# Mamba rounds of an audio tower: two residual sums made by TensorE with an identity product, and a new order of the round

### What is the reference?

```python
def _mamba(x, in_w, conv_w, conv_b, xproj_w, dtproj_w, dtproj_b, A_log, D_skip, out_w):
    xz = x @ in_w.T
    xin, z = jnp.split(xz, 2, axis=-1)
    xp = jnp.pad(xin, ((0, 0), (CONV - 1, 0), (0, 0)))
    xc = jax.nn.silu(conv_b + sum((conv_w[:, k] * xp[:, k:k + Ls, :] for k in range(CONV))))
    dbl = xc @ xproj_w.T
    ...
    dt = jax.nn.softplus(dtr @ dtproj_w.T + dtproj_b)
    dA = jnp.exp(dt[..., None] * A)
    dBx = dt[..., None] * Bs[:, :, None, :] * xc[..., None]
    def step(h, inp):
        dA_t, dBx_t, C_t = inp
        h = dA_t * h + dBx_t
        return (h, jnp.einsum('bds,bs->bd', h, C_t))
    ...
    y = (jnp.swapaxes(ys, 0, 1) + D_skip * xc) * jax.nn.silu(z)
    return y @ out_w.T

for d in range(5):
    x = _mamba(_ln(x, ...), ...) + x          # first residual sum
    h = _ln(x, ln2_g[d], ln2_b[d])
    h = jax.nn.gelu(h @ mlp_w1[d].T + mlp_b1[d], approximate=False)
    x = h @ mlp_w2[d].T + mlp_b2[d] + x       # second residual sum
```

### What was edited?

Both residual sums leave DVE. PE opens the accumulation of the output projection with an identity product of the group's x, and that of the second MLP product with one of `resid`; ACT copies the first result to `resid` and writes the second, with the bias b2, back to x. The slots of many pieces change, the states fed by POOL are 5 and 11 in place of 6 and 10, POOL's lead is 5 in place of 4, and the mean-centring product of round j+2 waits for `o_gl` in place of `o_x2`.

```diff
@@ -399,10 +399,10 @@
         LP, Y, BB, DBP, L0 = LNB, 1, 3, 4, 6
         db = ps[:, DBP:DBP + 2, :].rearrange("p k n -> p (k n)")[:, 0:2 * N]
         BC_ROW = 32
-        PSET = (6, 10)
+        PSET = (5, 11)
         NP = len(PSET)
         ORD = [n - sum(p < n for p in PSET) for n in range(STATES + 1)]
-        P_LEAD = 4
+        P_LEAD = 5
         prep = ssm
         pin = prep("pin", [P, LAYERS, 2 * P])
         pcw = prep("pcw", [P, LAYERS, 2 * TAPS])
@@ -461,10 +461,13 @@
 
 
 
-        SLOT = dict(conv=(0, 1, 6), gates=7.5, in_z=7.5, xproj=8.5, rows=8.5, rest=10, mid=11.5, low=13, dtproj=9.5,
-                    softplus=(10, 10.5, 11), dt=12.5, u=12,
-                    ahead_c=12.5, ahead_sq=13, ahead_v=13.5, ahead_rs=14, ahead_xh=14.5, ahead_xn=15, ahead_conv=15.5,
-                    y=3, out=3.5, x=4, c=4.5, sq=5, v=5.5, rs=6, xh=6.5, mlp1=(7.5, 8), mlp2=10.5, x2=12)
+        SLOT = dict(conv=(0, 0.5, 6.0), gates=7.5, in_z=7.5, xproj=8.5, rows=9.0, rest=7, mid=9.5, low=8, dtproj=9.5,
+                    softplus=(9.5, 10.0, 10.5), dt=12.5, u=12, ahead_c=12.5, ahead_sq=13.0, ahead_v=13.0,
+                    ahead_rs=13.0, ahead_xh=14.5, ahead_xn=15.0, ahead_conv=15.5, y=3, out=3.0, x=4, c=3.5, sq=4.5,
+                    v=5.0, rs=7.0, xh=6.5, mlp1=(7.5, 8), mlp2=10.0, x2=13.0)
+
+        def xgroup(j):
+            return xs[:, j % G, :] if isinstance(j, int) else xs[:, bass.ds(j % G, 1), :].squeeze(1)
 
         def mamba_rounds(eng, body, post):
 
@@ -878,7 +881,7 @@
                 if not (isinstance(j, int) and j == 0):
                     pe.wait_ge(p_dt.sem, p_dt.at(j - 1))
                 if not (isinstance(j, int) and j < 2):
-                    pe.wait_ge(o_x2.sem, o_x2.at(j - 3))
+                    pe.wait_ge(o_gl.sem, o_gl.at(j - 3))
                 nc.tensor.matmul(bank(L0), cent_w[:], xgroup(j), start=True, stop=True).then_inc(p_stat.sem, 1)
 
             def pre_var(j):
@@ -949,8 +952,9 @@
             def post_out(j):
                 pe.wait_ge(o_x2.sem, o_x2.at(j - 1))
                 pe.wait_ge(o_y.sem, o_y.at(j))
+                nc.tensor.matmul(bank(LP), ident[:], xgroup(j), start=True, stop=False)
                 for i in range(2):
-                    mm = nc.tensor.matmul(bank(LP), ow("out_w", P * i, P), yv[:, i, :], start=(i == 0), stop=(i == 1))
+                    mm = nc.tensor.matmul(bank(LP), ow("out_w", P * i, P), yv[:, i, :], start=False, stop=(i == 1))
                 mm.then_inc(o_out.sem, 1)
 
             def post_center(j):
@@ -972,12 +976,10 @@
 
             def post_mlp2(j):
                 pe.wait_ge(o_gl.sem, o_gl.at(j))
+                nc.tensor.matmul(bank(LP), ident[:], resid[:], start=True, stop=False)
                 for i in range(2):
-                    mm = nc.tensor.matmul(bank(LP), ow("w2", P * i, P), gl[:, i, :], start=(i == 0), stop=(i == 1))
+                    mm = nc.tensor.matmul(bank(LP), ow("w2", P * i, P), gl[:, i, :], start=False, stop=(i == 1))
                 mm.then_inc(o_m2.sem, 1)
-
-            def xgroup(j):
-                return xs[:, j % G, :] if isinstance(j, int) else xs[:, bass.ds(j % G, 1), :].squeeze(1)
 
             def pe_round(j, par, has_ahead, has_pre, has_post):
                 def beside(at):
@@ -1443,6 +1445,14 @@
                         dt[:, par, i, :].rearrange("p (b t) -> p b t", b=GB)[:, :, 1:T], ACT.Exp, scale=scale)
                 a.then_inc(s_da.sem, 1)
 
+            def post_x(j):
+                act.wait_ge(o_out.sem, o_out.at(j))
+                nc.scalar.copy(resid[:], bank(LP)).then_inc(o_x.sem, 1)
+
+            def post_x2(j):
+                act.wait_ge(o_m2.sem, o_m2.at(j))
+                nc.scalar.activation(xgroup(j), bank(LP), ACT.Identity, bias=ow("b2")).then_inc(o_x2.sem, 1)
+
             def post_square(j):
                 act.wait_ge(o_stat.sem, o_stat.at(j, 1))
                 nc.scalar.activation(sq2[:], bank(LP), ACT.Square).then_inc(o_root.sem, 1)
@@ -1484,8 +1494,12 @@
                         if at == SLOT["ahead_xn"]:
                             pre_affine(j + 2)
                     if has_post:
+                        if at == SLOT["x"]:
+                            post_x(j - 1)
                         if at == SLOT["sq"]:
                             post_square(j - 1)
+                        if at == SLOT["x2"]:
+                            post_x2(j - 1)
                         if at == SLOT["rs"]:
                             post_rstd(j - 1)
                     if at == SLOT["gates"]:
@@ -1512,10 +1526,12 @@
                     beside(n + 0.5)
 
             def act_post(j, par):
+                post_x(j)
                 post_square(j)
                 post_rstd(j)
                 post_affine(j)
                 post_gelu(j)
+                post_x2(j)
                 nc.scalar.preload_act_table_set("natural_log_exp_and_others")
 
             act.wait_ge(a_neg.sem, 2)
@@ -1999,20 +2012,11 @@
                 dve.wait_ge(s_skip.sem, s_skip.at(j))
                 nc.vector.tensor_tensor(yv[:], sz[:, par, :, :], ps[:, Y:Y + 2, 0:N], ALU.mult).then_inc(o_y.sem, 1)
 
-            def post_x(j):
-                dve.wait_ge(o_out.sem, o_out.at(j))
-                nc.vector.tensor_tensor(resid[:], xgroup(j), bank(LP), ALU.add).then_inc(o_x.sem, 1)
-
             def post_normalised(j):
                 dve.wait_ge(o_root.sem, o_root.at(j, 4))
                 if not (isinstance(j, int) and j == 0):
                     dve.wait_ge(o_xn.sem, o_xn.at(j - 1))
                 nc.vector.tensor_tensor(xh2[:], cn2[:], bank(LP), ALU.mult).then_inc(o_xh.sem, 1)
-
-            def post_x2(j):
-                dve.wait_ge(o_m2.sem, o_m2.at(j))
-                nc.vector.scalar_tensor_tensor(xgroup(j), bank(LP), ow("b2"), resid[:], ALU.add, ALU.add)\
-                    .then_inc(o_x2.sem, 1)
 
             def dve_round(j, par, has_ahead, has_pre, has_post):
                 def beside(at):
@@ -2022,12 +2026,8 @@
                     if has_post:
                         if at == SLOT["y"]:
                             post_y(j - 1, 1 - par)
-                        if at == SLOT["x"]:
-                            post_x(j - 1)
                         if at == SLOT["xh"]:
                             post_normalised(j - 1)
-                        if at == SLOT["x2"]:
-                            post_x2(j - 1)
                     if has_ahead:
                         if at == SLOT["ahead_xh"]:
                             pre_normalised(j + 2)
@@ -2041,9 +2041,7 @@
 
             def dve_post(j, par):
                 post_y(j, par)
-                post_x(j)
                 post_normalised(j)
-                post_x2(j)
 
             pre_normalised(0)
             pre_dt(0, 0)
```

### What does the profiler show before the change?

The page is one execution under the profiler, slowest core; times in us unless marked ns, Lnnn a source line. Parts: engine busy times, 40 slices in busy tenths (PEclk is TensorE's granted clock), DMA queues, the critical chain, the costliest instruction groups (busy, mean ns, idle before and its releaser), DMA issues.

```text
span 3496.1 us, 36775 instructions
## 1 busy us (share of the span) xinstructions
PE 2847.0 (81%) x8744; PEld 1455.9 (42%) x8744; DVE 2751.9 (79%) x2888; ACT 1898.0 (54%) x3518; POOL 2005.6 (57%) x916
## 2 busy tenths in 40 slices
PE   4788658888888888888888888888888876888875
PEld 2566323333333333333333333333333332777654
DVE  2655649989989898989989898998989896445356
ACT  2554446565665656565665656566565653444322
POOL 0000028787878878787877878787787883000022
PEclk8887679999999999999999999999999998777688
DMA  9000112222332323332223222223322333000012
GB/s 268 0 0 0 36 34 74 76 75 75 85 84 72 77 71 87 77 79 78 72 78 85 77 75 75 77 70 91 80 73 75 76 78 107 4 7 6 7 37 66
DMA packets 130536, 232.61 MB, mean 67 GB/s; under 512 B 16932, under 2 KB 121369, under 8 KB 129764
## 3 DMA queue, kind: packets, MB, share of 16 engines
q10 hardware_dynamic: 105600, 180.95, 20.0%
q1 hardware_dynamic: 22038, 46.21, 4.3%
q0 software_dynamic: 2752, 4.04, 0.4%
HBM read 202.18 MB, written 29.46 MB: 66 GB/s over the span
## 4 chain that ended last, share of the span: by engine, by line
PE 48%; DVE 21%; ACT 14%; issue 13%; ACTq 2%; DMA 1%; DVEq 1%; POOL 0%; SPq 0%; POOLq 0%
PE ps L939 13%; DVE arena L1992 6%; DVE ps L1981 6%; PE ps L895 6%; ACT arena L1441 3%; PE ps L903 2%; PE ps L1100 2%; PE ps L921 2%; PE ps L930 2%; PE ps L953 2%; PE ps L946 2%; PE ps L976 2%; PE ps L1088 2%; DVE arena L2000 1%; ACT L1500 1%
## 5 line engine op out<-in xcount | busy, mean ns | idle before, releaser
L1651 POOL TENSOR_TENSOR arena<-arena 128x968 f32<-128x968 f32 x640 | 1589.0, 2491 | 502.3 <-DVE arena L1992 489.6
L1992 DVE TENSOR_TENSOR_SCAN arena<-arena,ps 128x968 f32<-128x968 f32 x560 | 1214.6, 2169 | 43.3 <-DVE ps L1981 29.7
L939 PE MATMUL ps<-arena,ident 128*128 128x484 f32 x2560 | 1148.2, 571 | 42.6 <-DVE arena L2000 41.5
L1441 ACT ACTIVATE arena<-arena,nega 128x480 f32<-128x480 f32 x1280 | 810.3, 685 | 480.8 <-DVE arena L1992 471.1
L1981 DVE TENSOR_TENSOR ps<-arena,ps 128x968 f32<-128x968 f32 x560 | 654.7, 1169 | 156.6 <-PE ps L930 140.3
L939 PEld LDWEIGHTS ps<-arena,ident 128*128 128x128 f32 x2560 | 472.6, 190 | 446.2 <-issue 379.2
L930 PE MATMUL ps<-arena,sel 128*128 128x484 bf16 x560 | 209.8, 375 | 189.4 <-DVE ps L1981 189.4
L895 PE MATMUL ps<-arena,wk 128*128 128x484 f32 x640 | 290.0, 576 | 5.8 <-ACT arena L1364 5.8
L930 PEld LDWEIGHTS ps<-arena,sel 128*128 128x128 bf16 x560 | 53.8, 96 | 517.2 <-DVE ps L1981 484.0
L1672 POOL DMA_INDIRECT s_rows<-arena x32 | 34.3, 1071 | 372.0 <-DVE arena L2184 364.7
L1610 POOL PARTITION_ALL_REDUCE arena<-arena x1 | 0.4, 380 | 387.1 <-DVE arena L1914 387.1
(11 more groups left out here) (323 smaller groups left out, 4032.9 us busy)
## 6 DMA issues: line engine op xcount, KB each, us to landing
arena<-bc_rows ACTq DMA_DIRECT2D x720, 242.0 KB, 3.3
s_rows<-xs SPq DMA_DIRECT2D x1, 17424.0 KB, 48.4
arena<-w_dram SPq DMA_DIRECT2D x2, 2048.0 KB, 10.5
wp<-layers_dram SPq DMA_DIRECT2D x5, 518.0 KB, 4.1
wo<-layers_dram SPq DMA_DIRECT2D x5, 514.5 KB, 4.4
wk_rows<-arena SPq DMA_DIRECT2D x10, 256.0 KB, 2.0
wk<-wk_rows SPq DMA_DIRECT2D x5, 512.0 KB, 5.6
arena<-moe_rows_dram SPq DMA_DIRECT2D x1, 2560.0 KB, 18.3
```

The lines of the kernel that those rows point to most:

```text
L939: mm = nc.tensor.matmul(bank(Y + i), ident[:], gq[:, n % DB, i, :], start=(n == 0), stop=False)
L1441: a = nc.scalar.activation(dA[:, n % DB, i, :].rearrange("p (b t) -> p b t", b=GB)[:, :, 1:T], dt[:, par, i, :].rearrange("p (b t) -> p b ...
L1651: nc.gpsimd.tensor_tensor(gq[:, n % DB, :, :], hs[:, n % DB, :, :], cb[:, n % DB:n % DB + 1, :].to_broadcast([P, 2, N]), ALU.mult)\
L1992: nc.vector.tensor_tensor_scan(hs[:, n % DB, :, :].rearrange("p i t -> p (i t)"), dA[:, n % DB, :, :].rearrange("p i t -> p (i t)"), pdb.r ...
```

### How fast was the old version?

| | us |
|---|---|
| median of 3 runs | 3503.59 (3496.1 to 3512.85) |
| profiled execution, time | 3497.97 |
| profiled execution, span | 3496.1 |
| PE busy | 2847.0 (81%) |
| DVE busy | 2751.9 (79%) |
| ACT busy | 1898.0 (54%) |
| POOL busy | 2005.6 (57%) |

### What happened to the run time?

Faster: a run takes 3.8% less time than it did.

The changed kernel takes 3370.28 us (median of 4 runs, 3357.57 to 3389.43), against 3503.84 us for the kernel before in the same comparison: ratio 0.9623, 95% interval 0.9571 to 0.9674. That is 134 us, or 3.3 us in each of 40 rounds. The profiled execution has a span of 3368.8 us, 127.3 us less than the one before. The stretch from the first round to the last takes 121 us of these 127 (2369.6 and 2248.6 us for 39 rounds, from one dt operation on DVE to the next).

What follows compares the result with a forecast made beforehand. The 40 rounds set the time, with DVE's serial scan chain fed by PE in program order. Savings of 1.37 + 0.5 + 0.4 = 2.3 us in 39 rounds, about 88 us, gave 3,416 us, range 3,365 to 3,490.

Steps and rivals of the forecast that it cites:

- the term for the order: Order of PE's products in each round: 0.4 us of DVE's 3.6 us wait for the row broadcast would go.
- the term for the sums: The two sums leaving DVE: 1.37 us a round, and with them the 0.5 us wait before the first one.
- the wait for the rows: DVE waits 3.6 us a round for the row broadcast PE issues behind other products; 0.4 us was expected to go.
- the moved output projection: Projection runs before the first state sum, so ACT's eviction hides behind that sum; part of the ground for the 0.4 us.
- the two sums off DVE: Sums of 716 and 658 ns leave DVE, 1.37 us a round, plus 0.5 us waiting for the output projection.
- The way to the other side: PE keeps 8.8 us of gaps and gains 1.7 us: rounds of 61.9 us or more, near 3,545 us; slower 0.12.
- The risks named: Against the gain: POOL's wait after state 7 and ACT's two waits at state 13; both just fit.
- POOL's early wait for the next round's rows: POOL now waits for the next round's rows after state 7; followed, it just fits.
- The two ACT waits at state 13: ACT waits twice in a row at state 13; followed, it just fits.

### Why was the prediction right, and which term was too small?

**The main cause.** Before, PE issued the row of B for state 12 behind the dt projection, a state sum and the second MLP product, and DVE, which sets the pace, stood still 3.3 us in every round. With POOL feeding states 5 and 11 in place of 6 and 10 state 11 needs no row, and the row of state 12 is issued ahead of the last two. The kernel before with only this put in, and POOL's lead of 5 that came with it, took 3415.8 us against 3504.8, which is 2.6% of the total 3.8%; DVE's waits for rows fell from 82.0 us to 5.5 in a stretch of 1,400 us. The changed kernel with only this taken out took 3482.8 us. Moving the MLP product alone behind the row, in the kernel before, cut the longest wait from 3.3 to 1.7 us and the time from 3507.6 to 3469.9 us. No run separates the lead from the states.

**Right: direction, and where to look.** The forecast was 3,416 us (3,365 to 3,490) on the ground that the scan on DVE is a serial chain fed by PE. The time is 3370.3 us, inside the range near its lower end. 2.3 us a round were forecast; 3.3 were measured by the launch times, 3.1 by the rounds of the two traces. That the total still fell inside the range is in part luck: the term for the order was far too small and the term for the sums too large, and the two errors worked against each other.

**Mis-sized: the wait for the rows.** The forecast said that 0.4 us of the 3.6 us wait would go. In fact 3.2 us went, from 3.57 to 0.39, and 1.3 us came back as new waits: 0.87 us for POOL and 0.43 us for ACT. Net that is 1.9 us, not 0.4. The average of 3.6 us a round hid that nearly all of it is one wait at one state, which the change of the two states takes away whole. The forecast had named the pair of states, as slack for PE just after its extra work. It didn't see that the wait stood at state 12, or that the row of this state would be issued one state earlier, and it gave no reason for the size of 0.4.

**Wrong ground: the moved output projection.** The forecast put the gain of the order in part on the projection standing ahead of the first state sum, with the eviction hidden behind that sum. With all slots put back to their old places and the rest of the change kept, the kernel took 3369.0 us, the same as the changed kernel. The eviction is hidden (PE never waits for it in the stretch), but the moved slots as a whole gain nothing.

**Right in kind: the two sums off DVE.** The forecast was 1.37 us for the operations and 0.5 us for the wait ahead of the first, 1.9 us a round or 73 us. Alone, in the old order, the sums gave only 0.8% (3476.2 us): PE's added identity product stands ahead of the row of state 12 and stretched that wait from 3.3 to 4.1 us. With the new states in place and the old slots, the ratio goes from 0.9738 without the sums moved to 0.9614 with them. That is 1.2% or 43 us, 1.1 us a round; the two intervals leave 0.7 to 1.5. The rounds of the two traces, 59.05 and 57.3 us, give 1.7, of which about 0.4 is the 1.6 us wait at the gate that 7 of 23 rounds had and that is gone. So this term was too large by 0.2 to 0.8 us. One reason can be read from the timeline of the kernel before:

```profile
1512.63 1.17 DVE L1981 TENSOR_TENSOR ps<-arena,ps 128x968 f32<-128x968 f32 x1 [3.28 <-PE ps L930]
1513.72 0.72 DVE L2014 SCALAR_TENSOR_TENSOR xs<-ps,wo,arena 128x484 f32 x1
1514.35 2.16 DVE L1992 TENSOR_TENSOR_SCAN arena<-arena,ps 128x968 f32<-128x968 f32 x1
```

The record of the sum overlaps its neighbours. From the multiply to the scan it is 1.72 us with the sum between them and 1.21 us without one (1505.98 to 1507.19 in the same round), so a sum of 0.72 us cost DVE 0.51. In the pair of kernels above DVE's busy time fell by 1.1 us a round (55.1 to 54.0), not by 1.37. The products added to PE give another part back: PE is then busy 464 of 500 us, and DVE waits 35.4 us for rows in a stretch of 1,400 us, where without the new sums it was 5.5. The semaphore that the mean-centring product waits for changed with the sums; no run has it alone.

**DVE's ledger.** Its busy time in 1,400 us was 1264.8 us in 23 rounds and is 1314.8 us in 24.2, so 55.0 became 54.3 us a round, 0.7 less and not 1.37. Of the difference, 0.35 us is the scans of the POOL-fed states, whose mean rose from 2,149 to 2,326 ns; the rest is about what the sums' overlap with their neighbours takes off. The idle time fell from 5.9 to 3.5 us. The two make the 3.1 us by which a round of the trace got shorter; most of it is the idle time.

**The way to the other side did not come.** It had PE keep its 8.8 us of gaps per round while gaining two products. PE's gaps were mostly waits for DVE (160.8 of its 197.9 idle us in 23 rounds: 95.6 for the multiply ahead of a row, 41.0 for dt, 24.2 for the gate); as DVE stopped standing still they fell to 4.2 us a round (1,297.6 us busy in 1,400), and PE's busy time rose by 1.3 us. The forecast's own terms don't give its figure either: 52.1 us busy, 1.7 more and 8.8 of gaps make 62.6 us a round, not 61.9, and a time near 3,570 us.

**The risks named.** POOL's early wait for the next round's rows "just fit" by hand. POOL stands idle 6.26 us in it in the round shown below, and its next product makes DVE wait 1.0 us at the scan of state 12, in 20 of 24 rounds. It would have fitted but for something the forecast left out: that product starts together with the scan of state 11, and there takes 4.24 us in place of 2.3. The two ACT waits at state 13 don't show among DVE's waits. The 0.43 us for ACT stands elsewhere, at the normalisation: the change puts ACT's reciprocal root at slot 7 and leaves DVE's product that needs it at 6.5.

### What carries over to other kernels?

When a serial engine is fed by another in program order, split its total wait by place: a wait of 3.6 us a round was one gap of 3.3 us behind three products that the needed one didn't depend on. A small product that the pace-setting engine waits for belongs ahead of large ones that can wait, and a step that needs no such product, put just ahead of the crowded place, hides it. Expect the worth of an operation taken off the pace-setting engine only once the gap is gone: the same move was worth 0.7 us a round of the trace with the gap there and 1.7 without it (0.8% and 1.2% of the launch time, with intervals that overlap). And price such an operation by what its neighbours' start times would gain, not by the length of its record.

### What did the runs show of the hardware?

A scan on DVE whose inputs both lie in SBUF and a product on POOL do not overlap in these kernels: one of them waits for the whole of the other. In every kernel where the scan's record begins 0.16 us or more ahead, POOL is the one that waits. With the states 5 and 11 put into the kernel before, for instance:

```profile
1552.55 2.15 DVE L1992 TENSOR_TENSOR_SCAN arena<-arena 128x968 f32<-128x968 f32 x1
1552.71 4.07 POOL L1651 TENSOR_TENSOR arena<-arena 128x968 f32<-128x968 f32 x1 [1.34 <-DVE arena L1992]
```

POOL's product takes 2.27 us where no such scan runs beside it. In the kernel before, all 46 scans of this kind in the stretch begin 0.16 us ahead and keep 2.15 us, and POOL's product takes 4.04 to 4.07 us.

When the two begin within 0.03 us of each other, either can lose. In the new order with the sums left on DVE a scan took 4.27 us in place of 2.15, when it began 0.02 us after a POOL product of 2.27 us. In the changed kernel POOL's record is the long one in the round shown, though the two begin in the same order. From the timelines of DVE and of POOL in the changed kernel:

```profile
1517.80 2.15 DVE L2005 TENSOR_TENSOR_SCAN arena<-arena 128x968 f32<-128x968 f32 x1
```

```profile
1516.72 1.11 POOL L1641 TENSOR_TENSOR arena<-arena 128x484 f32<-128x484 f32 x1 [6.26 <-ACT arena L1393]
1517.78 4.24 POOL L1667 TENSOR_TENSOR arena<-arena 128x968 f32<-128x968 f32 x1
```

In four rounds of the stretch it is the scan that loses, and DVE then doesn't wait for POOL at state 12. One of them:

```profile
1112.22 2.28 POOL L1667 TENSOR_TENSOR arena<-arena 128x968 f32<-128x968 f32 x1
1112.25 4.28 DVE L2005 TENSOR_TENSOR_SCAN arena<-arena 128x968 f32<-128x968 f32 x1
```

A few nanoseconds go with who loses. In the changed kernel POOL's record begins 23 to 29 ns ahead in the four rounds in which the scan lost, and 17 to 22 ns ahead in the 20 in which POOL lost. In the new order with the sums on DVE it is 21 to 30 ns where the scan lost and 15 to 26 ns where POOL did, so the start on record is close to the order that counts, but isn't quite it.

The four long scans, 2.1 us over each, are the whole rise of the mean to 2,326 ns (4 x 2.1 / 48 = 0.18 us). Their rounds last 58.8 us, the other 20 in the mean 57.6. With the old slots in the changed kernel the mean is 2,148 ns, and there is no wait for POOL.

Scans that take one input from PSUM kept 2,168 to 2,170 ns in every kernel here. The Trainium skill has this in "SBUF — State Buffer", section "SBUF: two separate sides": the port pair that DVE and GpSimd share is an exclusive lock held for the whole instruction, also against a DVE operation with two SBUF inputs when the GpSimd one reads SBUF, and the one that starts first gets it. These traces agree that one blocks the other whole, and the 46 scans that began 0.16 us ahead and weren't delayed agree with the rest; in the changed kernel POOL began 0.02 us ahead on record in all 24 close cases and still lost 20 of them, so records that close don't settle who was first. An order which lines the two up therefore moves DVE's busy time by itself: the mean of these scans was 2,149 ns before, 2,148 with only the states moved, 2,326 in the changed kernel and 2,827 with the new order and the sums on DVE.

That is likely why the new slots looked no better than the old ones with the sums on DVE (3425.8 against 3415.8 us, intervals that overlap). With the new slots, rounds in which the scan lost last 59.6 us or more and the others 58.4; with the old slots the mean is 59.05. No run has the new slots with the states at 5 and 11 and without the collision.
